# Values projected once and spread over the state rows by SBUF transfers, with a rearranged drain

## The diff under test

The values of a unit are projected once, into the bank that the keys also use, and copied by ScalarE into a buffer vs. Sixteen transfers per unit, issued on one queue, write each group's 32 rows of vs four times, into the four strips of 32 rows of that group's kv buffer; kv gets two such buffers. VectorE multiplies them by the keys in place. The rows of the state are ordered by key feature first, and all weights follow that order. The first expert weights are loaded behind the transfers of unit 0; their high parts are made by ScalarE in units 1 and 2, the low parts by GpSimd. In the drain, the table of the first 45 tiles is computed ahead of the slots of unit 14, the first tile runs between the steps of unit 15, and the padding is stored after the loads of the first four tiles. The sum of slots (L1009) comes before the last scan.

```diff
-        vbank = (kbank, dbank, qbank, kbank)
+        vs = sb("vs", [P, UNIT])
+        kv = sb("kv", [P, 2, G, UNIT])
...
+        def turned_bank(s, k):
+            return ps[:, 3 - k if k in (0, 1) else 4 + 3 * s.par, :]
...
+            def spread_values(s, k):
+                if not has(k, 0, UNITS):
+                    return
+                sp.wait_ge(v_sb, s.n + 1)
+                wait(sp, scan_sb, (s.n - 1) * G)
+                for g in range(G):
+                    for k in range(DK):
+                        sp.dma_start(kv[k * 2 * H:(k + 1) * 2 * H, s.par, g, :], vs[g * 2 * H:(g + 1) * 2 * H, :]
+                                     ).then_inc(v_in[s.par], 16)
+            spread_values(Step(0, 0, XB), 0)
+            sp.dma_start(w1s[:], w1.rearrange("e d f -> d e f")).then_inc(w1_in, 16)
             for e in range(E):
                 sp.dma_start(w2s[:, e], ...).then_inc(expert_in, 16)
             sp.wait_ge(setup_pool, 4)
             sp.dma_start(rows[DUMP:DUMP + TS, :]..., padrow[:]).then_inc(dump_in, 16)
-            steps(sp, XB, XB, UNITS, UNITS - 1, XB, load_x)
+            for k in range(UNITS):
+                if k + 1 < UNITS:
+                    spread_values(Step((k + 1) // XB, (k + 1) % XB, XB), k + 1)
+                if k >= 1 and k + XB - 1 < UNITS:
+                    load_x(Step((k + XB - 1) // XB, (k + XB - 1) % XB, XB), k + XB - 1)
...
-            steps(sp, 0, RB, FULL, FULL - 1, RB, load_rows)
+            for k in range(RB):
+                load_rows(Step(0, k, RB), k)
             sp.wait_ge(pad_sb, 1)
             for e in range(E):
...
+            steps(sp, RB, RB, FULL, FULL - 1, RB, load_rows)
...
+            for e in range(0, E, 2): 
+                pool.wait_ge(w1hi_sb, e // 2 + 1)
+                nc.gpsimd.tensor_tensor(w1lo[:, e:e + 2, :], w1s[:, e:e + 2, :], w1hi[:, e:e + 2, :].bitcast(F32),
+                                        ALU.subtract).then_inc(w1lo_sb, 1)
...
+            def copy_v(s, k):
+                if has(k, 0, UNITS):
+                    act.wait_ge(v_ps, s.n + 1)
+                    wait(act, v_in[1 - s.par], (s.half + s.par) * (G * DK * 16))
+                    nc.scalar.activation(vs[:], kbank, ACT.Copy).then_inc(v_sb, 1)
...
                 row_fields(s - 2, k2)                                  # ScalarE, body
                 decay_exp(s, k)
+                copy_v(s + 1, kn)
                 square(s - 1, k1)
...
-                if k is not None and UNITS - E // 2 <= k < UNITS:
-                    split_lead(2 * (k - UNITS + E // 2))
+                if k in (1, 2):
+                    for e in range((k - 1) * E // 2, k * E // 2, 2):
+                        split_lead(e)
...
-                values(s, k, 1)                                        # TensorE, body
-                values(s, k, 2)
-                values(s, k, 3)
+                values(s + 1, kn)
                 residual(s - 1, k1)
                 keys(s + 1, kn)
...
                 decays(s + 1, kn)
-                values(s + 1, kn, 0)
                 queries(s + 1, kn)
...
+            pe.wait_ge(gate_sb, UNITS)                                 # TensorE, drain
+            pe.wait_ge(kv_sb, UNITS * G)
             turn_rows(Step(0, 0, RB), 0)
+            project_o(last, UNITS - 1)
+            hidden(Step(0, 0, RB), 0)
+            turn_rows(Step(0, 1, RB), 1)
+            positions(last, UNITS - 1)
...
-                    dve.wait_ge(v_ps, s.n * G + g + 1)
-                    wait(dve, scan_sb, (s.n - 1) * G + g + 1)
-                    v.tensor_tensor(kv[:, g], vbank[g], ks[:, s.par], ALU.mult).then_inc(kv_sb, 1)
+                        dve.wait_ge(v_in[s.par], (s.half + 1) * (G * DK * 16))
+                    v.tensor_tensor(kv[:, s.par, g], kv[:, s.par, g], ks[:, s.par], ALU.mult).then_inc(kv_sb, 1)
...
-            slot_terms(before, UNITS - 2, kbank[:, 0:TL * E])          # VectorE, drain
-            slots(before, UNITS - 2)
             dve.wait_ge(early_sb, 1)
             blocks(False)
             passed(FULL)
             places(0, FULL)
             ranges(0, FULL)
+            slot_terms(before, UNITS - 2, kbank[:, 0:TL * E])
+            slots(before, UNITS - 2)
+            head_sum(last, UNITS - 1)
+            dve.wait_ge(w1lo_sb, E // 2)
+            copy_weights(Step(0, 0, RB), 0)
+            head_apply(last, UNITS - 1)
...
+            split_rows(Step(0, 0, RB), 0)
```

## The program it belongs to

```python
q, k, v = split(x @ Wq), split(x @ Wk * SCALE), split(x @ Wv)
gate = silu(x @ Wg + bg)
log_gate = log_sigmoid(split(x @ Wg1 @ Wg2)) / 16
state = state * exp(log_gate)[..., None] + k[..., :, None] * v[..., None, :]   # per token
o = einsum('bhd,bhde->bhe', q, state)
o = (o - mean(o)) * rsqrt(var(o) + EPS)                                        # per head
x = layernorm(x + gate * o @ Wo)
w_topk, sel = top_k(x @ gate_w.T, 2); w_topk = softmax(w_topk)
y_e = silu(x @ w1[e]) @ w2[e]
x = layernorm(x + sum_e combine[:, e] * y_e)
```

## Baseline

| what | value |
|---|---|
| median of 3 runs | 575.27 us (574.19 to 576.41) |
| profiled execution, its time and its span | 576.29 us, 574.4 us |
| busy over the span | PE 505.1, PEld 409.2, DVE 430.0, ACT 329.2, POOL 303.6 us |
| stage A, 40 to 140 us: busy of 100 us | DVE 99.92, PE 93.69, ACT 68.19, POOL 55.04; granted TensorE clock 1.00 |
| stage A: same instruction in two successive units (heads, L677) | starts at 99.77 (cut by the window) and 113.12; scan of group 0 (L882) at 102.22 and 116.68 |
| copy of 512 columns PSUM to SBUF by ScalarE (L463, L489) | 0.60 us |
| projection of 512 columns (L637) | 599 ns mean, four in a row start 0.43 us apart |
| first kv multiply of unit 0 | starts at 17.05 us |
| last multiply by the queries of unit 15 ends | 243.72 us |
| heads of unit 15 in the drain (L677) | 6.25 us, from 243.91 |
| low parts of the weights on VectorE in the drain (L865) | 4 of 1.22 us |
| tiles, 285 to 450 us: busy of 165 us | PE 159.75, DVE 99.54, ACT 87.95, POOL 98.97 |
| tiles at full clock | one turn (L633) each 3.41 us |
| row load of a tile (L343), padding store (L353) | 2.1 us and 4.0 us from issue to landing |
| profiled DMA | 49.96 MB, mean 87 GB/s |

### Profiler output for the unedited kernel

One profiled execution on the slowest core, in us unless ns is written; L12 is line 12 of the kernel. 1 busy time (PEld: TensorE's weight loads), 2 busy tenths in 40 slices (PEclk: granted clock), 3 DMA queues, 4 the chain that ended last, 5 costly groups with the idle time before them and its releaser, 6 DMA issues. The chain is left out here.

```text
span 574.4 us, 13874 instructions
## 1 busy us (share of the span) xinstructions
PE 505.1 (88%) x3431; PEld 409.2 (71%) x3432; DVE 430.0 (75%) x1488; ACT 329.2 (57%) x746; POOL 303.6 (53%) x296
## 2 busy tenths in 40 slices
PE   5799999999999999655999999999969999992892
PEld 2366666666666666454999999999969999992330
DVE  1799999999999999977866666666626666660595
ACT  1566666666666777523555555555525555552287
POOL 0000766666666666667766666666635566664021
PEclk9999999999999999975999999999979999997797
DMA  8400111111111111122322222222332222212795
GB/s 291 146 20 19 57 57 56 57 57 57 56 56 56 56 39 37 40 60 63 91 79 83 74 78 74 80 82 74 107 98 60 74 75 70 78 46 66 281 345 186
DMA packets 41279, 49.96 MB, mean 87 GB/s; under 512 B 7039, under 2 KB 29828, under 8 KB 41248
## 3 DMA queue, kind: packets, MB, share of 16 engines
q1 hardware_dynamic: 32608, 32.60, 18.8%
q0 software_dynamic: 8640, 17.00, 9.0%
HBM read 27.19 MB, written 23.29 MB: 88 GB/s over the span
## 5 line engine op out<-in xcount | busy, mean ns | idle before, releaser
L411 POOL DMA_INDIRECT expert_rows<-yres,slot x128 | 144.8, 1131 | 133.4 <-ACT yres L535 56.1
L426 POOL DMA_INDIRECT expert_out<-yo,fdst x142 | 150.7, 1061 | 95.3 <-ACT yo L589 71.4
L808 PE MATMUL ps<-w2s,kv 128*128 x1136 | 139.1, 277 | 0.0
L808 PEld LDWEIGHTS ps<-w2s,kv 128*128 128x128 f32 x1136 | 133.8, 193 | 0.0
L637 PE MATMUL ps<-xs,wx 128*128 128x512 f32 x256 | 124.2, 610 | 3.1 <-DVE soft L859 1.7
L793 PE MATMUL ps<-xb,state_r 128*128 128x256 f32 x852 | 120.7, 291 | 2.4 <-DVE xb L1184 2.4
L793 PEld LDWEIGHTS ps<-xb,state_r 128*128 128x128 f32 x852 | 107.7, 193 | 2.8 <-DVE xb L1184 2.8
L577 ACT ACTIVATE kv<-ps 128x512 f32<-128x512 f32 x142 | 84.9, 598 | 28.1 <-PE ps L793 13.4
L589 ACT ACTIVATE yo<-ps,fw 128x128 f32<-128x128 f32 x142 | 44.4, 364 | 90.9 <-PE ps L808 90.9
L677 PEld LDWEIGHTS ps<-others_c,state 128*128 128x128 f32 x512 | 60.8, 199 | 27.2 <-DVE state L892 25.3
L882 DVE TENSOR_TENSOR_SCAN state<-dec,kv 128x512 f32<-128x512 f32 x64 | 77.9, 1219 | 0.7 <-ACT dec L472 0.3
(11 more groups left out here) (129 smaller groups left out, 583.7 us busy)
## 6 DMA issues: line engine op xcount, KB each, us to landing
xl<-expert_rows SPq DMA_DIRECT2D x71, 131.0 KB, 2.1
xs<-x SPq DMA_DIRECT2D x16, 256.0 KB, 2.8
state<-expert_out SPq DMA_DIRECT2D x16, 256.0 KB, 4.7
w1s<-expert_out SPq DMA_DIRECT2D x16, 256.0 KB, 5.4
out<-yres SPq DMA_DIRECT2D x16, 256.0 KB, 3.3
expert_out<-yo,fdst POOLq DMA_INDIRECT x142, 2.3
w1s<-w SPq DMA_DIRECT2D x1, 2048.0 KB, 10.3
w2s<-w SPq DMA_DIRECT2D x8, 256.0 KB, 5.8
```

The source lines that it names most:

```text
L411: pool.indirect_dma_start(out=rows, out_offset=bass.IndirectOffsetOnAxis(ap=slot[:, s % 2, m:m + 1], axis=0), in_=yres[:, s * TL + t, :], ...
L426: pool.indirect_dma_start(out=ybuf, out_offset=bass.IndirectOffsetOnAxis(ap=fdst[:, s.of(RB), t:t + 1], axis=0), in_=yo[:, s.of(RB), t, :] ...
L808: mm = nc.tensor.matmul(ps[:, 5 + s.par, t * P:(t + 1) * P], hb[:, s.par, f, t * P:(t + 1) * P], w2s[:, bass.ds(e, 1), f, :].rearrange("p ...
```

## Forecast, written ahead of the run

VectorE was taken to bound stage A, busy 99.92 of 100 us. Start +12, copy +12, drain -7 and padding -8 gave +9 us, about 584 us, with 8 chances in 10 for 571 to 600 us.

## Timing with the edit

The kernel now needs 4.2% more time.

The changed kernel takes 599.39 us (median of 4, 598.99 to 600.98) against 575.49 us before (574.19 to 576.41): a ratio of 1.042, 95% interval 1.039 to 1.045. The profiled execution took 598.99 us, with a span of 597.2 us against 574.4. It is slower by 23.9 us, where 9 were forecast.

The account below looks back on a forecast made before the run.

Parts of the forecast that it names:

- the issue time of the new transfers: Start of stage A: a transfer takes 0.46 us to issue, so the 16 of unit 0 take 7 us.
- the work of GpSimd: Low parts of the first expert weights: four subtractions of 1.22 us leave VectorE; no cost on GpSimd was named.
- the padding: Stall of 5.25 us at 424.64, where padding and rows came late, goes with its slow clock: 8 us gained.
- the start: Units 0 and 1: first multiply at 20.5 not 17.05, unit 1's transfers landing near 41 not multiplying at 29.00; 12 us lost.
- the copy between the heads and the square: Stage A: projection 0.43 and ScalarE copy 0.60 before the square, less 0.22 slack; about 0.8 us a unit, 12 lost.
- the drain: After stage A: table fits a wait for the heads, four subtractions leave VectorE; second tile starts some 7 us sooner.
- The clock: Risk, unsized: TensorE idles more, and a lower granted clock, as in unit 15's heads (6.25 against 3.84 us), adds time.

## Review

### Why the prediction missed the size

The forecast was slower, by 9 us, to 584 us within 571 to 600. The measured time is 599.4 us, slower by 23.9 us (22.8 in the spans of the two profiled executions). The direction and both places of the loss were right. The steps that failed are the issue time of the new transfers, the work of GpSimd, which was put at nothing, and the padding, whose new place was taken to be free.

| term, us | forecast | measured |
|---|---|---|
| the start, to the sum of unit 0 | +12 | +17.6 |
| the copy between the heads and the square | +12 | +12.4 |
| GpSimd beside VectorE in two units | none | +3.6 |
| the rest of the rhythm in stage A | none | +2.0 |
| the drain, to the second tile | -7 | -9.8 |
| the padding | -8 | -3.0 |
| together | +9 | +22.8 |

The measured column is read from the two profiled executions, except for the padding, which a run of its own shows. The "sum of unit n" is VectorE's reduction of the squared heads of unit n (units and tiles count from 0), and a stretch lies between two such sums.

**The main cause** is stage A. Before the change VectorE worked in it almost without a gap (99.92 of 100 us), so taking projections off TensorE could give nothing back, and what the spreading of the values makes VectorE wait for is lost: 35.6 us, 17.6 at the start and 18.0 in the fourteen stretches that follow. Two edits show it. With ScalarE's square put ahead of the new copy the kernel took 588.35 us, and with the second expert weights loaded later, unit by unit, 592.24 us; with both it took 579.70 us, so that 19.7 us are undone without touching the transfers of the values. About 16 us of the 35.6 stay (an estimate, 35.6 less 19.7). No run changed these transfers, so their own share is read from the traces and not shown by an experiment.

**The chain of the heads.** The prediction said that the copy of the values of the next unit, behind their projection, would stand between the heads and the square, and cost 0.43 + 0.60 - 0.22 us a unit, 12 us in fifteen units. The mechanism is right, and the total came out near it, at 12.4 us of waits, partly by luck: two errors cancel. The projection was priced too low: 0.43 us is the spacing of two instructions, and a projection is two of them. The page of the profile before shows it, with 256 matmuls of this line for 16 units of 8 projections. After the change the copy starts 0.90 us after the heads (205.73 to 206.63), and the square 0.49 later. That is 1.34 us more from the heads to the end of the square than before; less 0.22 us of slack it makes 1.12, and the wait measured 1.17 us. But it came in eleven stretches and not in fifteen. Swapping the two steps of ScalarE takes the wait away and 11.0 us off the time, with all 16 transfers a unit still there.

**The rest of the rhythm.** The prediction let the four subtractions of the low parts leave VectorE and gave them no cost on GpSimd. In the two stretches in which GpSimd made them, VectorE's comparison of 0.21 us took 1.86 us, and the stretches were 1.7 and 1.9 us longer than before. With the square first, the weights later and the low parts back on VectorE in the drain, the same two took 14.93 and 14.47 us in place of 15.86 and 16.43. The remaining 2.0 us went to no single wait and were not settled.

**The start.** The prediction had unit 1's first multiply at 41 in place of 29.00, it came at 46.98: 18 us late, not 12. The mechanism was right here too. The step that failed was the issue time, taken as 0.46 us from the loads of x, which are another form of transfer. The transfers of the values take 0.63 us each, 10.12 us for sixteen, twice in a row before unit 1 can start; that makes about 5.5 of the 6 us missed. They also began 0.9 us later than assumed, as the constants had landed later; this varies from run to run, and in the other runs they began at 11.18 to 12.75 us. With the second expert weights moved behind the transfers the multiply comes at 36.97 us; what stays is the 10 us of issuing per unit.

**The drain.** The forecast was that the second tile starts 7 us sooner. From the sum of unit 14 to the first products of tile 1, the second, it is 9.8 us less (35.6 - 25.8), and to those of tile 0 13.0 us less. The table now fits into the wait for the slow heads, and the four subtractions left VectorE: with the two edits above, putting them back in the drain made it 6.4 us longer from the sum of unit 15 to the first products (11.50 against 5.12). This term was good, and a little small.

**The padding.** The forecast was that the stall of 5.25 us at tile 45 goes, with the slow clock behind it, for 8 us. It went, but the stores now hold up the loads of tile 4: eight of them are issued from 296.86 to 305.06, and TensorE waits 3.29 us for that tile's rows and runs its next products at the slow clock (2.77 against 1.66 us). With the padding stores alone put back behind the loads of the first 45 tiles the kernel took 602.40 us, so their place is worth 3.0 us. The step that failed was to book the end of a stall without asking whom the moved work makes wait in its new place.

**The clock** was named as a risk, and played a small part: the granted clock of TensorE fell from 1.00 to 0.93 (110 to 230 us), but the heads, the longest products in VectorE's chain, kept their 3.84 us there. They slowed down, to 6.67 us, in unit 0, from 33.33 us, where VectorE had to wait for the transfers until 46.98 anyway.

### What to carry to other kernels

Where one engine has no gap, work taken off another is worth nothing, and each new step in front of the busy one has to be laid beside its slack: here 0.22 us of slack met 1.34 us of new work. Where a new step stands in an engine's order matters as much as what it costs: two lines swapped on ScalarE were worth 11.0 us. Count how many instructions a row stands for before its spacing is used as a price, and take the issue time of a transfer from one of the same form. Work moved to another engine or another place is not free there: ask whom it makes wait.

### What the runs showed of the hardware

- A multiply of VectorE with both inputs in SBUF, 0.67 us alone, took about 2.8 us while GpSimd subtracted (6.12 and 6.16 us for three, of which one ran free; 1.87 us with GpSimd's work taken away). A comparison of 128x64 took 1.86 us in place of 0.21 beside the same work. The Trainium skill, SBUF — State Buffer, section Who interferes with whom, states that a VectorE instruction with two SBUF inputs contends with a GpSimd instruction that reads SBUF. The runs agree. The scatters that GpSimd issues showed no such effect: with them in flight the multiplies of keys and values, now from SBUF alone, took 681 ns on average against 684 before (110 to 230 us).
- Sixteen transfers of 64 KB between SBUF rows take 10.0 to 11.4 us from the first issue to the last; for unit 0 that is 1.05 MB / 10.12 us = 104 GB/s, with the DMA engines busy for 0.37 of the time. The Trainium skill, SBUF — State Buffer, section The DMA setup-cost knee, advises 128 partitions and the largest single transfer, and puts 64 KiB transfers at about 138 GB/s; the trace is lower, for transfers of 32 partitions between SBUF rows, and its figure holds here. Whether fewer and larger transfers, or a second issuing queue, would be faster here was not tried.
- A unit's load of x took 0.33 us to issue in the loop before and 0.58 us after, the same 256 KB, now with its addresses fixed in the program and standing among the values' transfers. Which of the two makes it longer is open.
